# Two gate rows by a product, attention scores in two row halves, and the value product in four column groups, in a fused transformer kernel

## The chip, the cores and the metric

The kernel is one program on one core of a Trainium2 chip. The metric is device time in microseconds (us) of one execution. Its engines are TensorE (PE in the profile, with PEld for its weight loads), VectorE (DVE), ScalarE (ACT), GpSimd (POOL) and SyncE (SP), each with its own instruction stream, tied together by semaphores. TensorE runs at one of two clock levels, 1.2 or 2.4 GHz; the profile lists the level that was granted as a share of 2.4 GHz.

## The reference

A patch embedding, a causal attention layer with 16 heads, and a block with a mixture-of-experts attention (8 query heads, sharing keys and values) and a mixture-of-experts feed-forward (16 experts, two chosen for each token), over 64 sequences of 81 tokens of width 256:

```python
h = silu(patches @ W1 + b1) @ W2 + b2                     # 49 tokens of a sequence
h = concat([h, txt], axis=1)                              # and 32 text tokens: 81
q, k, v = split(layernorm(h) @ w_attn.T, 3)               # 16 heads of 16
att = softmax(q @ k.T / 4 + alibi + causal, axis=-1)      # 81 x 81 for each head
h = h + (att @ v) @ w_proj.T
h = h + ffn_block(layernorm(h))
...
gates = topk_gates(x @ ff_gate_w, 2)                      # in ffn_block, 16 experts
hid = relu(x @ w1[e] + b1[e])
out = sum_e (hid[e] @ w2[e]) * gates[e] + gates @ b2
```

## The kernel before

The work runs in 16 groups of four sequences (324 tokens). A loop body treats the attention layers of group g and, in between, the feed-forward of group g-1. That feed-forward is cut into 32 units (`UNITS`): "up" e computes expert e's hidden layer in six products of 324 columns, "down" e adds its output in six more. Each engine's program has its own `fill(n)`, which takes the next n units, and the units stand between the attention's steps at places that are written out by hand. Everything else also runs in the order in which it is written, engine by engine; an instruction that waits for a semaphore holds all that is behind it on its engine. The SP queue issues most transfers in the same manner.

The steps that the change touches, for each group:

- **Gate rows.** The 16 gates of each token are transposed by TensorE (`gates_transposed`), copied by ScalarE (`gates2_out`), written to DRAM by SP (`gates2_spread`) and read back spread over 128 partitions, one row for each expert, into a ring of three buffers. VectorE multiplies an expert's hidden layer by its row (`gated`, L1213); "up" 2 can only start on TensorE when `gated` of expert 0 is done.
- **Scores.** `s1_scores(b)` (L591) for sequence b: the eight heads of a 128-wide half of the queries are laid side by side in `q8`, each with zeros in the other heads' rows, so 12 products of 108 queries by 81 keys give all 16 heads. A product in float32 is two records in the trace, each with its own weight load. VectorE adds the bias and takes the maximum, GpSimd subtracts it, ScalarE takes the exponential.
- **Transposes of the weights of the softmax.** `p1_transposes` (L603) in three parts of four, each copied to SBUF by ScalarE (L902).
- **Value product.** `y1_product(b)` (L614): 16 products, one for each head, with the transposed softmax weights (81 x 81) as TensorE's stationary weights and 17 columns streaming: 16 of values and one of ones, whose result is the softmax's sum. VectorE takes the reciprocal of the 16 sums (L1275) and multiplies (L1276) into `y1`.
- **Turning it.** Eight transposes (L637) and two copies by ScalarE (L925) turn `y1` into `yT` for the projection (L645).

`s1` is double-buffered over sequences, and so are the PSUM banks `pa`: sequence b uses banks 2(b%2) and 2(b%2)+1, and its value product uses the second one.

## Time and profile before

| | |
|---|---|
| three runs | 2188.09, 2200.95, 2199.66 us; median 2199.66 us |
| profiled execution | 2214.2 us, span 2212.4 us |
| TensorE busy | 2064.2 us, 93% of the span |
| weight loads busy | 1794.8 us, 81% |
| VectorE, ScalarE, GpSimd busy | 1121.8, 790.2, 384.1 us |
| mean granted clock of TensorE | 0.919 of 2.4 GHz |

The profiled execution is one more run, a little longer than the three. Durations below come from it. A busy TensorE is not one at its peak: its records count as busy at either clock level, and while the columns of a small product wait for the next weights.

### The profile page before, as it was taken

How to read it: one execution, taken by the hardware profiler on the slowest of the kernel's cores; microseconds unless marked ns; L12 is line 12 of the kernel's file. 1: busy time of each engine (PE TensorE's matmuls, PEld its weight loads, DVE VectorE, ACT ScalarE, POOL GpSimd, SP SyncE). 2: the span in 40 equal slices, each digit the busy share in tenths (PEclk: the TensorE clock that was granted, in tenths of full speed). 3: DMA queues.
4: the chain of work that ended last, by engine and by line, in shares of the span. 5: the costliest groups of instructions: out<-in, count | busy, mean ns of one | idle time of the engine just before them, and what ended most of it. 6: DMA issues, size and time to landing. Idle time of an engine off the chain costs nothing.

```text
span 2212.4 us, 36670 instructions
## 1 busy us (share of the span) xinstructions
PE 2064.2 (93%) x13120; PEld 1794.8 (81%) x13120; DVE 1121.8 (51%) x3008; ACT 790.2 (36%) x1713; POOL 384.1 (17%) x342
## 2 busy tenths in 40 slices
PE   6889999999998999999999999999999999999997
PEld 5769888797887978879788887978879787787976
DVE  3445554644546445554555536445554555546544
ACT  2233433424333233333334333333333334334331
POOL 2012120311202012120221203112120121202110
PEclk8689999989899798999989999898999999999998
DMA  3222313122131222312223131222311223131222
GB/s 105 74 72 64 84 50 86 41 72 74 54 97 46 52 74 75 86 47 62 67 66 82 50 91 36 72 74 73 88 47 53 71 69 84 47 84 45 60 74 61
DMA packets 158654, 149.79 MB, mean 68 GB/s; under 512 B 71201, under 2 KB 146346, under 8 KB 154410
## 3 DMA queue, kind: packets, MB, share of 16 engines
q1 hardware_dynamic: 156586, 142.16, 23.3%
q10 hardware_dynamic: 1920, 5.31, 0.7%
q8 instruction: 136, 2.23, 0.4%
q14 instruction: 12, 0.10, 0.0%
HBM read 114.91 MB, written 32.51 MB: 67 GB/s over the span
## 4 chain that ended last, share of the span: by engine, by line
PE 80%; DMA 7%; DVE 6%; issue 3%; POOL 2%; SPq 1%; ACT 1%; DVEq 0%; ACTq 0%; POOLq 0%
PE pa L614 8%; PE pa L759 7%; PE pa L591 7%; PE pa L684 6%; PE pa L700 6%; PE p_acc L545 4%; PE pa L603 3%; PE pa L500 3%; PE p_up L533 3%; PE p_acc L547 3%; PE p_acc L548 3%; PE p_up L535 3%; PE p_up L534 3%; PE pa L512 3%; PE pa L720 2%
## 5 line engine op out<-in xcount | busy, mean ns | idle before, releaser
L872 ACT ACTIVATE hid_hi<-gated 128x324 fp32r<-128x324 f32 x256 | 121.1, 473 | 563.9 <-PE p_acc L548 404.9
L1213 DVE SCALAR_TENSOR_TENSOR gated<-p_up,ff_b,gate 128x324 f32<-128x324 f32 x256 | 141.4, 552 | 235.7 <-PE p_up L535 157.6
L533 PE MATMUL p_up<-xn_hi,w_hi 128*128 128x324 f32 x512 | 184.4, 360 | 38.9 <-DVE gated L1213 38.9
L591 PE MATMUL pa<-qeT,sr 128*108 128x81 f32 x1536 | 200.6, 296 | 21.1 <-issue 14.4
L591 PEld LDWEIGHTS pa<-qeT,sr 128*108 128x108 f32 x1536 | 192.2, 211 | 28.3 <-issue 20.5
L1061 POOL TENSOR_TENSOR scores_room<-scores_room,s2max 108x486 f32<-108x486 f32 x128 | 128.3, 1002 | 420.0 <-DVE s2max L1270 420.0
L545 PE MATMUL p_acc<-hid_hi,w_hi 128*128 128x324 f32 x512 | 193.2, 377 | 1.6 <-DVE hid_lo L1185 1.3
L614 PEld LDWEIGHTS pa<-ctxT,p1T 81*81 81x81 f32 x2048 | 187.6, 178 | 1.1 <-ACT p1T L902 0.8
L614 PE MATMUL pa<-ctxT,p1T 81*81 81x17 f32 x2048 | 187.6, 241 | 0.5 <-ACT p1T L902 0.5
L759 PE MATMUL pa<-turns,ctxT 128*108 128x256 f32 x768 | 175.2, 381 | 0.5 <-ACT ctxT L966 0.5
L1045 POOL TENSOR_TENSOR rstd<-vareps,neg_half 108x3 f32<-108x3 f32 (+1 forms) x48 | 48.5, 1010 | 695.9 <-DVE vareps L1130 410.5
L535 PE MATMUL p_up<-xn_lo,w_hi 128*128 128x324 f32 x512 | 168.7, 329 | 0.0
L534 PE MATMUL p_up<-xn_hi,w_lo 128*128 128x324 f32 x512 | 168.2, 328 | 0.0
L547 PE MATMUL p_acc<-hid_hi,w_lo 128*128 128x324 f32 x512 | 164.4, 321 | 0.0
L548 PE MATMUL p_acc<-hid_lo,w_hi 128*128 128x324 f32 x512 | 163.7, 320 | 0.0
L700 PE MATMUL pa<-krel,qeT 128*108 128x242 f32 x768 | 163.5, 369 | 0.0
L759 PEld LDWEIGHTS pa<-turns,ctxT 128*108 128x108 f32 x768 | 130.4, 173 | 35.7 <-issue 5.9
L1185 DVE SCALAR_TENSOR_TENSOR hid_lo<-gated,hid_hi 128x324 fp32r<-128x324 f32 x256 | 148.1, 578 | 16.4 <-ACT hid_hi L872 16.4
L700 PEld LDWEIGHTS pa<-krel,qeT 128*108 128x108 f32 x768 | 131.5, 173 | 27.2
L1071 POOL TENSOR_TENSOR sr<-sr,scores_room 108x486 f32<-108x486 f32 x48 | 57.7, 1202 | 551.5 <-DMA scores_room<-rel_scratch 551.4
L1320 DVE COPY sr<-pa 108x484 f32<-108x484 f32 x64 | 42.3, 662 | 206.4 <-PE pa L700 206.4
L684 PE MATMUL pa<-nT,turns 128*128 128x324 f32 x512 | 142.2, 436 | 0.0
(163 smaller groups left out, 3841.0 us busy)
## 6 DMA issues: line engine op xcount, KB each, us to landing
gate<-gate_scratch SPq DMA_DIRECT2D x256, 162.0 KB, 3.2
rel_scratch<-sr SPq DMA_DIRECT2D x64, 407.5 KB
turns<-moa_qw_in SPq DMA_DIRECT2D x16, 1024.0 KB, 7.0
turns<-moa_ow_in SPq DMA_DIRECT2D x16, 1024.0 KB, 4.8
xT<-x_in SPq DMA_DIRECT2D x16, 588.0 KB, 5.6
turns<-alibi_in SPq DMA_DIRECT2D x16, 410.1 KB
scores_room<-rel_scratch SPq DMA_DIRECT2D x128, 51.3 KB
out<-src ACTq DMA_DIRECT2D x16, 324.0 KB
```

What stands on the lines that cost most here:

```text
L533: mm(up, w1_hi[:, e, c, :], xn2_hi[:, c, :], start=(c == 0), stop=False)
L534: mm(up, w1_lo[:, e, c, :], xn2_hi[:, c, :], start=False, stop=False)
L535: last = mm(up, w1_hi[:, e, c, :], xn2_lo[:, c, :], start=False, stop=(c == DC - 1))
L545: mm(p_acc[m][:, 0:GT], w2_hi[:, e, cols], hid_hi[:, e % 2, :], start=(e == 0), stop=False)
L547: mm(p_acc[m][:, 0:GT], w2_lo[:, e, cols], hid_hi[:, e % 2, :], start=False, stop=False)
L548: last = mm(p_acc[m][:, 0:GT], w2_hi[:, e, cols], hid_lo[:, e % 2, :], start=False, stop=False)
L591: last = mm(pa[2 * (b % 2) + c][0:PT, i * T:(i + 1) * T], q8[:, c, b, i * PT:(i + 1) * PT], kT[:, c, b * T:(b + 1) * T], start=True, stop= ...
L614: last = mm(pa[2 * (b % 2) + 1][0:T, h * (HD1 + 1):(h + 1) * (HD1 + 1)], p1T[:, h * T:(h + 1) * T], v_aug[:, b, h, :], start=True, stop=True)
L684: last = mm(pa[i][:, 0:GT], moa_qw[:, c, e, :], nT[:, c, :], start=(c == 0), stop=(c == DC - 1))
L700: last = mm(pa[n % 4][0:PT, i * KW:(i + 1) * KW], qeT[:, b, (2 * j + i) * PT:(2 * j + i + 1) * PT], krel[:, b, :], start=True, stop=True)
L759: mm(dst, ctxT[:, e, t * TT:(t + 1) * TT], moa_ow[:, e, :], start=(e == 0), stop=False)
L1185: V.scalar_tensor_tensor(hid_lo[:, e % 2, :], gated[:, e % 2, :], 0.0, hid_hi[:, e % 2, :].bitcast(F32), ALU.max, ALU.subtract).then_inc(h ...
```

## The change

Five edits, made together.

- Gate rows 0 and 1 (`DIRECT`) no longer come from DRAM. TensorE multiplies the transposed gates by a constant that picks one expert and repeats it for 128 columns, into the bank `p_acc`, ahead of "up" 0 and "up" 1; ScalarE copies the result to the ring. Rows 2 to 15 still go through DRAM.
- The scores take the queries' rows in two halves of 64, each holding four heads. Products of the two halves alternate, on rows 0 to 63 and 64 to 127 of the array, into two banks. The count stays 12 for a sequence; `q8` is half as large, and so is the work that fills it. All of them now wait for VectorE's output of sequence b-2, where before the first six didn't; the two filler units between the parts of the second sequence's scores stand behind it.
- In the value product the values are now the stationary weights, 32 columns wide (two heads, one of which is zeros), and the 81 x 81 softmax weights stream. Four such products go to the four groups of 32 columns of the array, 16 in all, and 16 more have ones as weights, for the sums. The result is already turned, so the transposes and copies of `yT` are gone; VectorE takes the reciprocal of 162 sums in each of 128 partitions and writes `yT`. All 32 products wait for all three copies of L902.
- One filler unit moves from ahead of the second normalisation's transposes (`FILL_LN`) to the stretch after the relative scores (`FILL_S2`).
- The memset `ones()` before each group's value product now clears two 16-wide columns of zeros for each pair of heads, 1024 elements in each of 81 partitions, where it wrote 64 ones.

```diff
+HR = HC // 2
...
+HEADS = [c * HC + r * HR + j for r in range(2) for c in range(DC) for j in range(HR)]
...
-FILL_LN, FILL_S2 = 8, 3
+FILL_LN, FILL_S2 = 7, 4
...
-RING = 3
+RING, DIRECT = 3, 2
...
+        ones_pair = sb("ones_pair", [T, 4, HD1])
...
-        y1 = ctxT[0:T].rearrange("p e t -> p (e t)")[:, 0:NB * D].rearrange("p (b d) -> p b d", b=NB)
+        y_rec = ctxT[:].rearrange("p e t -> p (e t)")[:, 2 * NB * D:2 * NB * D + 2 * DC * T].rearrange("p (i m t) -> p i m t", i=2, m=DC)
...
+        v_pairs = ctxT[0:T].rearrange("p e t -> p (e t)")[:, 0:2 * NB * D].rearrange("p (n k d) -> p n k d", k=4, d=HD1)
...
-                    sp.wait_ge(g2T_act.sem, g2T_act.at(gb, 1))
+                    sp.wait_ge(g2_rows_act.sem, g2_rows_act.at(gb, 1))
                     sp.dma_start(gate2_dram.ap(), g2_rows[4 * EF:5 * EF, :]).then_inc(gate2_out.sem, 16)
                     sp.wait_ge(gate2_out.sem, gate2_out.at(gb, 16))
-                    for e in range(RING):
+                    for e in range(DIRECT, RING):
...
+                            if e < DIRECT:
+                                if e == 0:
+                                    pe.wait_ge(g2T_act.sem, g2T_act.at(gb, 1))
+                                mm(p_acc[e][:, 0:GT], expert_of[:, e:e + 1].broadcast_to((3 * EF, FH)), g2T[:, :],
+                                   start=True, stop=True).then_inc(gate_ps.sem, 1)
...
+                                pe.wait_ge(gate_act.sem, gate_act.at(gb, DIRECT))
...
-                def s1_scores(b, chunks):
-
-                    for c in chunks:
-                        if b == 0 and c == 0:
-                            pe.wait_ge(qk_act.sem, qk_act.at(g, 4))
-                        elif b == 0:
-                            pe.wait_ge(q8_pool.sem, q8_pool.at(g, 1))
-                        elif b == 1 and c == 0:
-                            pe.wait_ge(v_act.sem, v_act.at(g, 2))
-                            pe.wait_ge(ones_dve.sem, ones_dve.at(g, 1))
-                        elif c == 1 and b >= 2:
-                            pe.wait_ge(y1_dve.sem, y1_dve.at(g, b - 1))
-                        for i in range(NP):
-                            last = mm(pa[2 * (b % 2) + c][0:PT, i * T:(i + 1) * T], q8[:, c, b, i * PT:(i + 1) * PT],
-                                      kT[:, c, b * T:(b + 1) * T], start=True, stop=True)
-                        last.then_inc(s1_ps.sem, 1)
+                def s1_scores(b):
+
+                    if b == 0:
+                        pe.wait_ge(qk_act.sem, qk_act.at(g, 4))
+                        pe.wait_ge(q8_pool.sem, q8_pool.at(g, 1))
+                    elif b == 1:
+                        pe.wait_ge(v_act.sem, v_act.at(g, 2))
+                        pe.wait_ge(ones_dve.sem, ones_dve.at(g, 1))
+                    else:
+                        pe.wait_ge(y1_dve.sem, y1_dve.at(g, b - 1))
+                    for c in range(DC):
+                        for i in range(NP // 2):
+                            n = c * NP // 2 + i
+                            for r in range(2):
+                                half = slice(64 * r, 64 * r + 64)
+                                last = mm(pa[2 * (b % 2) + r][0:PT, n * T:(n + 1) * T], q8[half, c, b, i * PT:(i + 1) * PT],
+                                          kT[half, c, b * T:(b + 1) * T], start=True, stop=True)
+                                if n == NP - 1:
+                                    last.then_inc(s1_ps.sem, 1)
...
                 def y1_product(b):
-                    for h in range(NH):
-
-                        if h in (0, 5, 10):
-                            pe.wait_ge(p1T_act.sem, p1T_act.at(g, 3 * b + h // 5 + 1))
-                        if h == 0:
-                            pe.wait_ge(p1T_act.sem, p1T_act.at(g, 3 * b + 2))
-                        last = mm(pa[2 * (b % 2) + 1][0:T, h * (HD1 + 1):(h + 1) * (HD1 + 1)],
-                                  p1T[:, h * T:(h + 1) * T], v_aug[:, b, h, :], start=True, stop=True)
+                    into = pa[2 * (b % 2) + 1]
+                    for k in range(3):
+                        pe.wait_ge(p1T_act.sem, p1T_act.at(g, 3 * b + k + 1))
+                    for m in range(DC):
+                        for k in range(2):
+                            for j in range(HC // 2):
+                                h = m * HC + 2 * j + k
+                                n = HEADS.index(h)
+                                last = mm(into[32 * j:32 * j + 32, m * T:(m + 1) * T],
+                                          v_pairs[:, b * NH // 2 + h // 2, 2 * k:2 * k + 2, :].rearrange("p k d -> p (k d)"),
+                                          p1T[:, n * T:(n + 1) * T], start=(k == 0), stop=(k == 1))
+                    for m in range(DC):
+                        for k in range(2):
+                            for j in range(HC // 2):
+                                h = m * HC + 2 * j + k
+                                n = HEADS.index(h)
+                                last = mm(into[32 * j:32 * j + 32, (DC + m) * T:(DC + m + 1) * T],
+                                          ones_pair[:, 2 * k:2 * k + 2, :].rearrange("p k d -> p (k d)"),
+                                          p1T[:, n * T:(n + 1) * T], start=(k == 0), stop=(k == 1))
                     last.then_inc(y1_ps.sem, 1)
 
-                s1_scores(0, (0, 1))
+                s1_scores(0)
...
-                s1_scores(1, (0,))
-                fill(1)
-                s1_scores(1, (1,))
-                fill(1)
+                s1_scores(1)
+                fill(2)
...
-                        s1_scores(b + 2, (0, 1))
+                        s1_scores(b + 2)
...
                 pe.wait_ge(y1_dve.sem, y1_dve.at(g, NB))
-                for m in range(DC):
-                    for b in range(NB):
-                        last = nc.tensor.transpose(pa[m][:, b * T:(b + 1) * T], y1[:, b, m * 128:(m + 1) * 128],
-                                                   ident[0:T, 0:T])
-                    last.then_inc(yT_ps.sem, 1)
                 fill(1)
 
-                pe.wait_ge(yT_act.sem, yT_act.at(g, DC))
...
+                                act.wait_ge(gate_ps.sem, gate_ps.at(gb, e + 1))
+                                A_(gate[:, e, :], p_acc[e][:, 0:GT], ACT.Copy).then_inc(gate_act.sem, 1)
...
-                    A_(g2T[:, :], p_acc[1][0:3 * EF, 0:GT], ACT.Copy)
-                    A_(g2_rows[4 * EF:5 * EF, :], p_acc[1][4 * EF:5 * EF, 0:GT], ACT.Copy).then_inc(g2T_act.sem, 1)
+                    A_(g2_rows[4 * EF:5 * EF, :], p_acc[1][4 * EF:5 * EF, 0:GT], ACT.Copy).then_inc(g2_rows_act.sem, 1)
+                    A_(g2T[:, :], p_acc[1][0:3 * EF, 0:GT], ACT.Copy).then_inc(g2T_act.sem, 1)
...
-                for m in range(DC):
-                    act.wait_ge(yT_ps.sem, yT_ps.at(g, m + 1))
-                    A_(yT[:, m, :], pa[m][:, 0:GT], ACT.Copy).then_inc(yT_act.sem, 1)
...
-                V.memset(v_aug[:, :, :, HD1:HD1 + 1], 1.0).then_inc(ones_dve.sem, 1)
-
+                V.memset(v_pairs[:, :, 1:3, :], 0.0).then_inc(ones_dve.sem, 1)
+
+            V.memset(ones_pair[:, 1:3, :], 0.0)
+            V.memset(ones_pair[:, 0:4:3, :], 1.0)
...
+                                dve.wait_ge(gate_act.sem, gate_act.at(gb, e + 1))
+                            else:
+                                dve.wait_ge(gate2_in[e % RING].sem,
+                                            gate2_in[e % RING].at(gb, 16 * (e // RING + (e % RING >= DIRECT))))
...
-                    y = pa[2 * (b % 2) + 1][0:T, 0:NH * (HD1 + 1)].rearrange("p (h d) -> p h d", h=NH)
-                    step(g, V.reciprocal(y_rec[:, b % 2], y[:, :, HD1]))
-                    V.tensor_tensor(y1[:, b, :].rearrange("p (h d) -> p h d", h=NH), y[:, :, 0:HD1],
-                                    y_rec[:, b % 2].unsqueeze(2).broadcast_to((T, NH, HD1)), ALU.mult).then_inc(y1_dve.sem, 1)
+                    y = pa[2 * (b % 2) + 1][:, 0:2 * DC * T].rearrange("p (k m t) -> p k m t", k=2, m=DC)
+                    step(g, V.reciprocal(y_rec[:, b % 2], y[:, 1]))
+                    V.tensor_tensor(yT[:, :, b * T:(b + 1) * T], y[:, 0], y_rec[:, b % 2], ALU.mult).then_inc(y1_dve.sem, 1)
```

Left out are the declarations, the masks laid out for four heads, and the two constants.

TensorE's program at the start of a group, from the transpose of the gates (`gparts`) to the first filler unit (`p_up`); before:

```order
L562 MATMUL p_acc<-ident,gparts 80x108 x3
L586 ISA
L591 MATMUL pa<-qeT,sr 108x81 x6
L533 MATMUL p_up<-xn_hi,w_hi 128x324
L534 MATMUL p_up<-xn_hi,w_lo 128x324
L535 MATMUL p_up<-xn_lo,w_hi 128x324
```

and with the change:

```order
L571 MATMUL p_acc<-ident,gparts 80x108 x3
L593 ISA
L602 MATMUL pa<-qeT,sr 108x81 x12
L538 MATMUL p_acc<-g2T,expert_of 128x324
L542 MATMUL p_up<-xn_hi,w_hi 128x324
L543 MATMUL p_up<-xn_hi,w_lo 128x324
L544 MATMUL p_up<-xn_lo,w_hi 128x324
```

The second sequence's scores now stand whole ahead of the first unit, and the product that makes a gate row (`expert_of`) between them.

TensorE's program for one sequence in the first group, with what an instruction waits for, from the third part of the transposes (L603) over the value product (L614) to the scores of the sequence after next (L591); before:

```order
L603 MATMUL pa<-ident,scores_room 81x108 [waits p1T_act]
L603 MATMUL pa<-ident,scores_room 81x108 x3
L614 MATMUL pa<-ctxT,p1T 81x17 [waits p1T_act]
L614 MATMUL pa<-ctxT,p1T 81x17 x4
L614 MATMUL pa<-ctxT,p1T 81x17 [waits p1T_act]
L614 MATMUL pa<-ctxT,p1T 81x17 x4
L614 MATMUL pa<-ctxT,p1T 81x17 [waits p1T_act]
L614 MATMUL pa<-ctxT,p1T 81x17 x5
L591 MATMUL pa<-qeT,sr 108x81 x6
L591 MATMUL pa<-qeT,sr 108x81 [waits y1_dve]
L591 MATMUL pa<-qeT,sr 108x81 x5
```

and with the change:

```order
L615 MATMUL pa<-ident,scores_room 81x108 [waits p1T_act]
L615 MATMUL pa<-ident,scores_room 81x108 x3
L628 MATMUL pa<-p1T,ctxT 32x81 [waits p1T_act]
L628 MATMUL pa<-p1T,ctxT 32x81 x15
L636 MATMUL pa<-p1T,ones_pair 32x81 x16
L602 MATMUL pa<-qeT,sr 108x81 [waits y1_dve]
L602 MATMUL pa<-qeT,sr 108x81 x11
```

The wait for ScalarE's copies now holds the whole value product, the wait for VectorE (`y1_dve`) all 12 score products where it held six, and 32 products of 81 columns stand where 16 of 17 columns stood.

## Rows read from the trace of the kernel before

**Rows 1.** The page: busy time, share and instructions of each engine

```profile
PE 2064.2 (93%) x13120; PEld 1794.8 (81%) x13120; DVE 1121.8 (51%) x3008; ACT 790.2 (36%) x1713; POOL 384.1 (17%) x342
```

**Rows 2.** PE's longest waits: line, awaited: us in total, times, longest

```profile
PE pa L711 <- DVE sr L1339: 45.9, 19, 3.1
PE p_up L533 <- DVE gated L1213: 38.9, 16, 3.6
```

**Rows 3.** Chain that ended last, in time, start of a group

```profile
573.86 2.54 DMA gate_scratch<-g_rows
576.42 3.17 DMA gate<-gate_scratch
```

**Rows 4.** Windows over the scores-to-projection stretch of three groups; PEclk is the third-last column

```profile
174.40:215.30 40.90, 39.29 (x354) 38.83 (x353) 20.65 (x47) 14.59 (x31) 8.00 (x8) 0.87 0.26 82
...
569.90:617.50 47.60, 45.15 (x353) 44.80 (x354) 19.46 (x39) 14.64 (x30) 8.00 (x8) 0.76 0.24 71
...
2041.80:2082.40 40.60, 39.10 (x354) 38.54 (x353) 20.38 (x46) 15.04 (x31) 8.00 (x8) 0.88 0.26 65
```

**Rows 5.** The same view, short windows inside the second of these stretches

```profile
577.80:580.20 2.40, 0.00 (x0) 0.00 (x0) 0.58 (x2) 0.00 (x0) 0.00 (x0) 1.00 0.46 133
581.00:594.40 13.40, 13.40 (x79) 13.35 (x78) 6.14 (x11) 3.79 (x9) 3.00 (x3) 0.50 0.30 89
594.60:598.00 3.40, 3.40 (x43) 3.40 (x43) 0.96 (x2) 1.70 (x4) 0.00 (x0) 1.00 0.13 36
598.10:601.40 3.30, 3.30 (x21) 3.30 (x20) 1.80 (x4) 0.00 (x0) 0.00 (x0) 0.50 0.06 15
```

**Rows 6.** Timeline, PE and ACT: start, us from first start to last end, records

```profile
569.87 2.50 PE L591 MATMUL pa<-qeT,sr 128*108 128x81 f32 x24 [1.10 <-issue]
...
604.71 2.43 PE L614 MATMUL pa<-ctxT,p1T 81*81 81x17 f32 x32
...
604.91 0.53 ACT L902 ACTIVATE p1T<-pa 81x432 f32<-81x432 f32 x1 [0.66 <-PE pa L603]
```

**Rows 7.** Timeline, PE, products with few weight columns or few rows

```profile
647.46 0.73 PE L730 MATMUL p_up<-ident,gates 81*8 81x81 f32 x8
...
679.14 3.62 PE L759 MATMUL pa<-turns,ctxT 128*108 128x256 f32 x16
682.68 0.68 PE L760 MATMUL pa<-moa_ob,nT 8*108 8x256 f32 x2
683.29 0.87 PE L485 MATMUL pa<-ident,hT 128*108 128x128 f32 x6
```

**Rows 8.** Groups by line and shape: count, busy us, mean ns, idle before

```profile
L730 PE MATMUL p_up<-ident,gates 81*8 81x81 f32 x128 | 11.6, 234 | 0.0
...
L637 PE MATMUL pa<-ident,ctxT 81*128 81x81 f32 x128 | 18.9, 321 | 0.8 <-DVE ctxT L1276 0.8
...
L1337 DVE RECIPROCAL s2fac<-s2fac 108x6 f32<-108x6 f32 x64 | 11.5, 180 | 0.6
```

**Rows 9.** Timeline, DVE, after a value product

```profile
607.18 0.25 DVE L1275 RECIPROCAL y_rec<-pa 81x16 f32<-81x16 f32 x1 [1.52 <-PE pa L614]
607.46 0.42 DVE L1276 TENSOR_TENSOR ctxT<-pa,y_rec 81x256 f32<-81x256 f32 x1
```

**Rows 10.** Timeline, DVE and PE, the memset and the normalisation behind it

```profile
557.23 0.11 DVE L1110 MEMSET ctxT<- 81x64 f32 x1
...
559.86 1.06 DVE L1135 TENSOR_SCALAR normed_room<-moa_x,meanvar,rstd 108x256 f32<-108x256 f32 x3
...
561.28 0.72 PE L456 MATMUL p_up<-ident,normed_room 108*128 108x108 f32 x6
```

**Rows 11.** Timeline, DVE and PE, the moved unit's old place

```profile
625.20 1.06 DVE L1157 TENSOR_SCALAR normed_room<-h_res,meanvar,rstd 108x256 f32<-108x256 f32 x3
...
626.90 0.32 PE L533 MATMUL p_up<-xn_hi,w_hi 128*128 128x324 f32 x1
...
627.80 0.72 PE L456 MATMUL pa<-ident,normed_room 108*128 108x108 f32 x6
```

More of the change, by code:

```diff
@@ L113, in build @@
         ident = sb("ident", [128, 128])
-        head_of = sb("head_of", [128, HC])
+        head_of = sb("head_of", [128, HR])
         neg_half = sb("neg_half", [TT, 2 * NT])
@@ L191, in build @@
         g2T = sb("g2T", [3 * EF, GT], F32R)
+        expert_in = sb("expert_in", [3 * EF, DIRECT])
+        expert_of = sb("expert_of", [3 * EF, DIRECT], F32R)
         g2_rows = sb("g2_rows", [5 * EF, GT])
@@ L226, in build @@
         gate2_out = signal("gate2_out", 16)
-        gate2_in = [signal(f"gate2_in{i}", 16 * len(range(i, EF, RING))) for i in range(RING)]
+        gate2_in = [signal(f"gate2_in{i}", 16 * len([e for e in range(DIRECT, EF) if e % RING == i])) for i in range(RING)]
         ones_dve = signal("ones_dve")
@@ L288, in build @@
         xn2T_act = signal("xn2T_act", 2)
+        g2_rows_act = signal("g2_rows_act")
         g2T_act = signal("g2T_act")
+        gate_ps = signal("gate_ps", DIRECT)
+        gate_act = signal("gate_act", DIRECT)
         acc_act = signal("acc_act", DC)
@@ L848, in queries0 @@
                               ACT.Copy, scale=head_of[:, h:h + 1])
-                if heads[-1] == HC - 1:
+                if heads[-1] == HR - 1:
                     last.then_inc(qk_act.sem, 1)
@@ L1008, in body @@
                 if do_next:
-                    queries0(g + 1, range(2, HC))
+                    queries0(g + 1, range(2, HR))
                     keys(g + 1)
@@ L1030, in _ @@
             queries1(0)
-            queries0(0, range(HC))
+            queries0(0, range(HR))
             keys(0)
@@ L1051, in queries1 @@
                 for b in range(NB):
-                    last = nc.gpsimd.tensor_tensor(q8[:, 1, b].rearrange("p (h t) -> p h t", h=HC),
-                                                   q1[:, b * T:(b + 1) * T].unsqueeze(1).broadcast_to((128, HC, T)),
-                                                   head_of[:, :].unsqueeze(2).broadcast_to((128, HC, T)), ALU.mult)
+                    last = nc.gpsimd.tensor_tensor(q8[:, 1, b].rearrange("p (h t) -> p h t", h=HR),
+                                                   q1[:, b * T:(b + 1) * T].unsqueeze(1).broadcast_to((128, HR, T)),
+                                                   head_of[:, :].unsqueeze(2).broadcast_to((128, HR, T)), ALU.mult)
                 last.then_inc(q8_pool.sem, 1)
@@ L1294, in body @@
                     V.tensor_scalar(moa_qb[:, :], moa_qb[:, :], HD ** -0.5, None, ALU.mult)
+                    V.tensor_copy(expert_of[:, :], expert_in[:, :])
                     for b in range(NB):
@@ L1475 @@
         "ident": np.eye(128, dtype=np.float32),
-        "alibi": bias.astype(np.float32).swapaxes(0, 1).reshape(DC, NP, PT, T).transpose(2, 0, 1, 3).reshape(PT, DC, NP * T),
-        "head_of": np.repeat(np.eye(HC, dtype=np.float32), HD1, axis=0) * np.float32(HD1 ** -0.5),
+        "alibi": bias.astype(np.float32).swapaxes(0, 1).reshape(DC, 2, NP // 2, PT, T).transpose(3, 1, 0, 2, 4).reshape(PT, 2, NP * T),
+        "head_of": np.tile(np.repeat(np.eye(HR, dtype=np.float32), HD1, axis=0), (2, 1)) * np.float32(HD1 ** -0.5),
     }
+    arrays["expert_of"] = np.tile(np.eye(EF, dtype=np.float32)[:, 0:DIRECT], (3, 1))
     arrays = {name: np.ascontiguousarray(a) for name, a in arrays.items()}
```

15 lines of the change are left out of this document (5 added, 10 removed).

## The prediction

> **What bounds the kernel now.** The busy times first: TensorE is busy for 93% of the span, the next engine, VectorE, for 51% [rows 1]. So TensorE's own time and its waits set the end, and the others count where TensorE waits for them. Two waits are long: 45.9 us for the softmax factors of the second attention (L711 behind L1339) and 38.9 us in 16 waits for `gated` [rows 2]. The chain of waits says what the second one is: a write to DRAM of 2.54 us and a read back of 3.17 us, one after the other [rows 3].
>
> Then the clock. I cut the trace into the stretches from the first score product to the projection, one for each group. In the 15 that hold filler units they last 44.0 us on average, between 40.6 and 47.6; with c the clock column, 2(1 - c) of a stretch ran at the lower level of 1.2 GHz, which is 10.6 us of the first, 22.8 us of the longest and 15.2 us of the mean one [rows 4]. From the first to the longest, 12.2 us more at the lower level go with 6.7 us more of time: 0.55 us for each. So half clock takes 15.2 x 0.55 = 8.4 us of a mean stretch. Inside one stretch, the level is 1.00 while TensorE stands idle for the gate row, and 0.50 in the 13.4 us after it; it is 1.00 again while a value product runs and 0.50 right after that, with no idle time at all [rows 5]. In that value product, weights of 81 columns are loaded for 17 that stream.
>
> **The change part by part.** There are 64 sequences in 16 groups. Durations are at the upper level; the clock is a term of its own.
>
> *Gate rows.* The 38.9 us go: "up" 2 needs row 0, which now takes a product and a copy. The rows that still use DRAM are wanted by units that come later than the 5.7 us of the round trip. The two products stream 324 columns each, as a product of the units does, 0.32 us [rows 11]: 32 x 0.32 = 10 us. Sum -29 us.
>
> *Scores.* 24 records take (2.50 - 0.23)/23 = 99 ns each, 0.23 us being a last record's own length, as that of L730 [rows 6, 8]. L759 streams 256 columns in 216 ns [rows 7], two passes at 2.4 GHz; 81 columns are then 67.5 ns, so the loads of 108 weight columns set the pace here. A sequence costs 24 x 0.099 = 2.37 us. If the halves of the array work side by side, a pair takes the time of one product and this is halved: 64 x 1.18 = 76 us. If loads still go one after the other, nothing is won. No row shows two products at work on different rows. I take the -76 us, because the halves share neither rows nor banks.
>
> *Value product.* Before, 32 records take (2.43 - 0.23)/31 = 71 ns, 2.28 us for a sequence [rows 6]. After, there are 32 products of two records. The nearest row is L730, with 8 weight columns and the same 81 streaming: (0.73 - 0.23)/7 = 71 ns for a record, so the load is hidden and the streaming of 67.5 ns is what is left [rows 7, 8]. One after the other, 64 records cost 4.5 us, +143 us in all. Four groups fully at once would cost 1.14 us, -73 us. The two records of a product use the same columns and must follow each other, and the next product starts behind them, so only the second record of one group can run beside the first record of the next: 32 x 71 ns = 2.27 us, nothing gained or lost. I take that, 0 us.
>
> L730 reloads the same columns on the same rows under a running product. The Trainium skill ("TensorE: Matmul & The Clock Gate", Part 3) says that a weight load overlaps a running product only where the row groups differ; here all four column groups share their rows, and by that rule the 64 loads of 32 columns would lie bare, an estimate of 64 x 27 ns = 1.7 us for a sequence by its P/1.2. L730's pitch of 71 ns disagrees, and the measurement decides. On the other side, its "TensorEngine Tiling (Array Packing)", Key Properties, says that tiles load and multiply in parallel; no row here shows it.
>
> *Transposes of y1.* 18.9 us of TensorE go [rows 8]; the copies behind them had been covered by a unit. -19 us.
>
> *New waits.* (a) All of the value product now waits for the third copy of L902. That copy ended at 605.44, where the value product had started at 604.71 [rows 6]: 0.73 us, with the semaphore 0.75, 64 times, +48 us. (b) The scores of sequences 2 and 3 stand behind VectorE's output of sequences 0 and 1. The reciprocal of 6 elements takes 0.180 us, that of 16 takes 0.254 [rows 8, 9]: 7.4 ns for each more, where the multiplication of 256 takes 0.42 us in all. For 162 elements that makes 0.25 + 146 x 0.0074 = 1.33 us; at the multiplication's pace it would be 0.4. I take 1.33. With the multiplication of 162 (0.35) and the gaps seen between them (0.04, 0.03 and as much again), 1.85 us, in which TensorE has nothing else queued: 32 times, +59 us. With the cheap reciprocal it is 0.9 us, 30 us less. (c) After the fourth sequence one unit of 0.90 us (from 626.90 to 627.80 [rows 11]) covers half of this: +0.95 x 16 = +15 us. Sum +122 us.
>
> *Forms of tiles.* L760 uses 8 rows, its neighbours 128. The sixteen products ahead of it run at 216 ns and would be done at 682.60; it starts at 682.68, and its two records, 213 ns of streaming each, delay the next line to 683.29 [rows 7]. In and out cost 0.69 - 0.43 = 0.26 us. After the change about nine such edges in a group aren't under a wait: 9 x 0.13 = 1.2 us, 16 times, +19 us.
>
> *Memset.* From 64 to 1024 elements: 0.11 us becomes at least 0.11, at most 16 times that, 1.8. I take 0.9, the middle. The normalisation behind it ended at 560.92, TensorE came at 561.28 [rows 10], so 0.36 is covered: about 0.4 us, +6 us (0 to +21).
>
> *Moved unit.* At its old place VectorE was done at 626.26 and TensorE arrived at 627.80, 1.5 us later [rows 11]; a unit less leaves 0.6. At the new place it falls into the wait for L1339, 2.4 us on average [rows 2], whose chain of DMA, VectorE and GpSimd doesn't begin earlier: 15 x 0.9 = -14 us.
>
> *Clock.* Both things that stood ahead of the lower level go: the idle time for the gate row, and the 17-column products. But new idle time of 1.85 us comes twice in a group. The bounds are all of 15 x 8.4 = 126 us returned, and none. I take two thirds, because each new wait is shorter than the 2.4 us before, and what lies between them streams without pause: -84 us.
>
> Sum: -29 - 76 + 0 - 19 + 122 + 19 + 6 - 14 - 84 = -75 us. The profiled execution would go from 2214 to 2139 us; it is 14.5 us longer than the median of the three runs, so against 2199.66 I say **2125 us**. That this is faster rests on the clock: at the upper level alone, the new waits eat what the scores and the gate rows give.
>
> **The rivals.**
>
> *The value products go one after the other.* For it: the trace shows nothing in this kernel running side by side on TensorE, and float32 records are long. Against: they share no columns. +143 us gives 2268, slower. It decides from the point where 2048 products take 75 us more than I assume, 37 ns each, that is 108 ns for a product instead of 71. A milder form is that the products overlap and their weight loads lie bare: 81 columns take 71 ns in the old value product, 32 would take 28, 4096 loads +115 us, 2240. That is what the rule on row groups named above would do here.
>
> *The scores gain nothing*, since their pace is that of weight loads: +76 us gives 2201, no change. For it: the 99 ns per record is above the 67.5 of streaming.
>
> *The new waits hold the clock down as the old one did*: +84 us gives 2209, no change. For it: 2.4 us of idle time did it; against: 1.85 is less, and the rest of the stretch has become denser.
>
> *The change does more than I think*: four groups at once, 2125 - 73 = 2052, or the cheap reciprocal, 2125 - 30 = 2095.
>
> *Neither of the two tilings works side by side*: 2125 + 143 + 76 = 2344.
>
> **How the numbers follow.** A gain or loss of under 1% (22 us) I count as no change, since that is about what a measurement of this kernel can tell. My forecast, between 2085 and 2170 with the bounds of reciprocal and clock, gets 0.42; the serial value product 0.18, of which 0.03 for its milder form; the scores without gain 0.14; the low clock 0.11; four groups at once 0.11; neither tiling 0.04. Faster: 0.40 of the forecast, 0.11, and 0.03 from milder forms of the two middle ones, 0.54. The same: 0.20 from those two and 0.01, 0.21. Slower: 0.18, 0.04 and 0.03, 0.25. The range from 2055 to 2245 holds the forecast, the two middle cases, half of the fast one and the milder serial ones, about 8 in 10.
>
> **What would show it.** The wait of L533 for `gated` gone. The score products of a sequence within 1.2 us; a value product of 2.3 us (4.5 would be serial, 1.2 fully at once), each with idle time of 0.75 us before it that ends at ScalarE's L902. Twice in a group an idle time of 1.85 us before the scores, ended by VectorE, with a reciprocal of 1.3 us in it. A clock column of about 0.94 over these stretches, which would last about 40 us. The wait for L1339 shorter by 0.9 us. I am wrong if the reciprocal is cheap, if either tiling's records keep their pitch, or if the stretch shows the lower level as long as before.

## The result, and the profile after

The changed kernel takes 2138.56 us (median of 4 runs, 2134.17 to 2145.73), the kernel before, timed beside it, 2195.18 us (2188.09 to 2200.95). The ratio is 0.9747, with a 95% interval from 0.9702 to 0.9791: 56 us or 2.5% faster. I had said 2125 us, between 2055 and 2245, so 75 us less. The profiled execution took 2137.02 us, 77 us less than the profiled one before, which was itself 19 us longer than the median of 2195.18.

The busy times of the page, which answer to [rows 1]:

```profile
PE 1895.8 (89%) x15072; PEld 1590.6 (74%) x15072; DVE 1175.6 (55%) x3011; ACT 764.8 (36%) x1649; POOL 340.0 (16%) x342
```

TensorE runs 1952 instructions more and is busy 168 us less, but the span falls by only 77 us: more than half of what its work lost has come back as idle time. The longest waits of TensorE (line, awaited: us in total, times, longest) answer to [rows 2]:

```profile
PE pa L602 <- DVE yT L1297: 63.5, 32, 8.4
PE pa L628 <- ACT p1T L920: 40.2, 64, 0.7
PE pa L726 <- DVE sr L1360: 38.4, 17, 3.3
PE p_up L460 <- DVE normed_room L1152: 21.0, 16, 2.2
PE pa L676 <- ACT nT L947: 19.5, 16, 1.3
...
PE p_up L542 <- DVE yT L1297: 9.6, 15, 0.7
```

The wait for `gated` is gone. The scores (L602) wait for VectorE, the value products (L628) for ScalarE's third copy, as foretold. Two waits weren't foretold: L460 stood at 3.0 us before, L676 at 0.7.

One sequence in the timeline of TensorE (start, us from the first start to the last end, records, the idle time before), which answers to [rows 6], and VectorE in it, which answers to [rows 9]:

```profile
843.21 0.53 PE L615 MATMUL pa<-ident,scores_room 108*81 108x108 f32 x4
844.36 0.77 PE L628 MATMUL pa<-p1T,ctxT 81*32 81x81 f32 x32 [0.62 <-ACT p1T L920]
844.95 0.75 PE L636 MATMUL pa<-p1T,ones_pair 81*32 81x81 f32 x32
847.35 1.37 PE L602 MATMUL pa<-qeT,sr 64*108 64x81 f32 x24 [1.65 <-DVE yT L1297]
```

```profile
845.76 1.17 DVE L1296 RECIPROCAL ctxT<-pa 128x162 f32<-128x162 f32 x1 [1.40 <-PE pa L636]
846.97 0.33 DVE L1297 TENSOR_TENSOR yT<-pa,ctxT 128x162 f32<-128x162 f32 x1
```

The 24 score records of a sequence take 1.37 us in all, (1.37 - 0.23)/23 = 50 ns for each, where it was 99 [rows 6]. The 32 records of a half of the value product start 844.95 - 844.36 = 0.59 us apart from those of the other half: 18 ns for each. That is a quarter of the 71 ns of [rows 8], with all four column groups at work. The reciprocal takes 1.17 us (I had worked out 1.33), and the scores wait 1.65 (1.85).

Three of the 15 stretches from the first score to the projection, for [rows 4] (PEclk is the third-last column):

```profile
698.80:734.70 35.90, 29.40 (x476) 26.61 (x476) 23.27 (x42) 14.78 (x31) 8.00 (x8) 0.95 0.29 85
951.50:987.90 36.40, 29.38 (x476) 26.67 (x476) 23.27 (x42) 14.74 (x31) 8.00 (x8) 0.95 0.29 84
438.30:478.50 40.20, 33.69 (x475) 30.84 (x476) 22.54 (x40) 14.61 (x31) 7.99 (x8) 0.83 0.28 76
```

They are the shortest, one in between and the longest. The mean is 37.2 us with 6.4 us at the lower level, where it was 44.0 us with 15.2.

### The profile page after: what moved, and what is told of

It is laid out like the page before. It is cut to its first block, busy times and chain, and to the rows that moved or that the text cites. A ratio compares the mean times of both kernels' runs of the same rounds, so it can differ in the third digit from the quotient of the medians.

```text
span 2135.2 us, 40459 instructions
## 1 busy us (share of the span) xinstructions
PE 1895.8 (89%) x15072; PEld 1590.6 (74%) x15072; DVE 1175.6 (55%) x3011; ACT 764.8 (36%) x1649; POOL 340.0 (16%) x342
## 4 chain that ended last, share of the span: by engine, by line
PE 59%; issue 20%; DVE 12%; ACT 4%; DMA 2%; POOL 2%; SPq 1%; DVEq 0%; ACTq 0%; POOLq 0%
PE pa L715 7%; PE pa L699 7%; PE pa L602 5%; PE pa L615 4%; PE p_up L542 3%; PE p_acc L554 3%; DVE ctxT L1296 3%; PE pa L516 3%; PE p_up L543 3%; PE p_up L544 3%; PE pa L469 2%; PE pa L628 2%; PE pa L660 2%; PE p_acc L556 2%; PE p_acc L557 2%
## 5 line engine op out<-in xcount | busy, mean ns | idle before, releaser
L542 PE MATMUL p_up<-xn_hi,w_hi 128*128 128x324 f32 x512 | 181.9, 355 | 9.6 <-DVE yT L1297 9.6
L602 PE MATMUL pa<-qeT,sr 64*108 64x81 f32 x1536 | 105.4, 286 | 66.4 <-DVE yT L1297 63.5
L544 PE MATMUL p_up<-xn_lo,w_hi 128*128 128x324 f32 x512 | 163.7, 320 | 0.0
L602 PEld LDWEIGHTS pa<-qeT,sr 64*108 64x108 f32 x1536 | 93.1, 195 | 82.7 <-DVE yT L1297 69.8
L1288 DVE TENSOR_TENSOR scores_room<-pa,turns 108x486 f32<-108x486 f32 x128 | 84.2, 658 | 80.1 <-PE pa L602 80.1
L699 PEld LDWEIGHTS pa<-nT,turns 128*128 128x128 f32 x512 | 96.2, 190 | 39.6
```

Source lines behind the costliest of these rows:

```text
L542: mm(up, w1_hi[:, e, c, :], xn2_hi[:, c, :], start=(c == 0), stop=False)
L544: last = mm(up, w1_hi[:, e, c, :], xn2_lo[:, c, :], start=False, stop=(c == DC - 1))
L602: last = mm(pa[2 * (b % 2) + r][0:PT, n * T:(n + 1) * T], q8[half, c, b, i * PT:(i + 1) * PT], kT[half, c, b * T:(b + 1) * T], start=True, ...
L699: last = mm(pa[i][:, 0:GT], moa_qw[:, c, e, :], nT[:, c, :], start=(c == 0), stop=(c == DC - 1))
```

## The experiments

Each kernel was compared with the kernel before on the same chip; a single time stands where one run was enough. First the two tilings.

### Is it the four column groups? (e1)

The changed kernel, with the products of one column group behind one another:

```diff
-for m in range(DC):
-    for k in range(2):
-        for j in range(HC // 2):
...
+for j in range(HC // 2):
+    for part in range(2):
+        for m in range(DC):
+            for k in range(2):
+                pair = (ones_pair[:, 2 * k:2 * k + 2, :] if part else
+                        v_pairs[:, b * NH // 2 + h // 2, 2 * k:2 * k + 2, :])
...
```

> The changed kernel, with the value products in another order: all products of one column group follow one another, so that neighbours in the queue always share their columns. Theory: the four column groups work at once, which gives 17.6 ns for a record; then this order brings back 67 to 71 ns for a record, 4.5 us for a sequence instead of 1.1, 64 x 3.4 = +216 us, about 2355 us. Rival: the records became short for another reason (32 weight columns instead of 81), and the groups don't overlap: the pitch stays at 17.6 ns and the time at 2139 us. A third possibility, records of one group overlap in pairs: about 35 ns, +72 us, 2210 us.

Measured: 2295.07 us, 157 us more than the changed kernel. In the timeline the records of the first group and what follows:

```profile
1302.69 0.75 PE L631 MATMUL pa<-p1T,ctxT 81*32 81x81 f32 x8 [0.62 <-ACT p1T L915]
1303.28 0.51 PE L631 MATMUL pa<-p1T,ones_pair 81*32 81x81 f32 x5
1303.56 0.26 PE L631 MATMUL pa<-p1T,ctxT 81*32 81x81 f32 x1
1303.63 0.23 PE L631 MATMUL pa<-p1T,ones_pair 81*32 81x81 f32 x1
1303.66 0.23 PE L631 MATMUL pa<-p1T,ctxT 81*32 81x81 f32 x1
```

Eight records of one group take 0.75 us, (0.75 - 0.23)/7 = 74 ns each. Where one group ends and the next begins (from 1303.56 on) the records of both alternate at 30 to 70 ns. So a sequence takes 3.7 us, not the 4.5 of a row without seams, and the cost is 157 us, not 216. The same instructions in another order: the groups work at once, the rival falls.

### Is it the two halves of the rows? (e2)

```diff
-for c in range(DC):
-    for i in range(NP // 2):
-        n = c * NP // 2 + i
-        for r in range(2):
+for r in range(2):
+    for c in range(DC):
+        for i in range(NP // 2):
+            n = c * NP // 2 + i
```

> The changed kernel, with all score products of one row half before those of the other, so that neighbours in the queue share their rows. Theory: the two halves work at once, and 48 ns for a record is half of 97; then a sequence takes 2.3 us instead of 1.16, 64 x 1.16 = +74 us, about 2213 us. Rival: a weight load of 64 rows costs half of one of 128, and nothing overlaps: the pitch stays at 48 ns and the time at 2139 us. In between, the 67.5 ns that 81 streaming columns need: +29 us, 2168 us.

Measured: 2241.91 us, 103 us more than the changed kernel. A row of the timeline, and one stretch, with the clock column as above:

```profile
1276.59 2.19 PE L602 MATMUL pa<-qeT,sr 64*108 64x81 f32 x24 [1.65 <-DVE yT L1297]
```

```profile
1397.20:1441.90 44.70, 38.29 (x475) 35.48 (x475) 23.34 (x42) 15.06 (x31) 8.00 (x8) 0.81 0.25 68
```

A sequence takes 2.19 instead of 1.37 us, 64 x 0.82 = 52 us, less than the 74 expected since one seam overlaps here too. The other half is the clock: 17.0 us of this stretch are at the lower level (44.7 x 2 x 0.19), where the changed kernel has 3.4 to 6.8 in most. With neighbours on the same rows the pace of before is back, so the halves work at once. In this order neighbours also write to the same bank, which they don't in the changed kernel, and no run separates the two; that one bank alone doesn't force products apart is shown by the value products, which overlap within one.

### The gate rows alone (e3)

The kernel before with the product `expert_of` x `g2T`, the copy behind it and the waits on them, as in the diff of the change (ScalarE's two copies of the transposed gates change places too), and nothing else.

> The kernel before, with the first two gate rows made by a product and a copy and nothing else of the change. By the terms of the prediction, at the upper clock level: 38.9 us of waits for the gate row go and 10 us of products come, -29 us, ratio 0.987. Theory that the idle time for the gate row is what brings the lower level of TensorE's clock into the attention stretches: the 15.2 us at the lower level in a stretch fall to about 5, another -84 us, together -113 us, ratio 0.949. Theory that the value products with 17 columns bring it: the 15.2 us stay, ratio 0.987.

Measured: 2136.69 us, ratio 0.9711 [0.9652, 0.9769]. This one part gives as much as the whole change. Three of its stretches:

```profile
561.50:599.50 38.00, 37.99 (x354) 37.38 (x355) 19.23 (x39) 15.10 (x32) 8.01 (x8) 0.92 0.28 80
819.80:855.20 35.40, 35.33 (x355) 34.59 (x356) 19.40 (x40) 14.55 (x32) 8.00 (x8) 1.00 0.31 86
1073.90:1112.20 38.30, 38.29 (x355) 37.77 (x356) 19.16 (x38) 14.88 (x32) 8.00 (x8) 0.91 0.28 79
```

TensorE has practically no idle time in them. The mean stretch is 38.9 us with 8.1 us at the lower level: half of the 15.2 goes with the wait, the other half stays without one. Both theories were half right.

### All but the gate rows (e12)

```diff
-RING, DIRECT = 3, 2
+RING, DIRECT = 3, 0
...
```

The product, its constant and its copy go with it.

> The changed kernel with all three first gate rows read back from DRAM again, as in the kernel before; the two tilings, the new waits and the moved unit stay. The gate rows alone gave a ratio of 0.971 and the whole change 0.975. Theory: the rest of the change gives back what it wins (scores -74 us, value products -73, transposes -19 against waits of 40, 63 and 10 us, edges of tile forms, the memset and the moved unit), so this kernel runs as the one before, ratio 1.00, with about 15 us at the lower clock level in each attention stretch and the wait of 38.9 us for the gate row. Rival: the 17-column products lower the clock as well, and taking them away alone brings the upper level back: 0.975. A second rival: the waits for VectorE lower the clock by themselves, ratio 1.02.

Measured: 2166.75 us, ratio 0.9846 [0.9803, 0.9888], between theory and rival: by itself the rest of the change gains 1.5%.

```profile
PE p_up L538 <- DVE gated L1230: 23.3, 16, 2.7
```

```profile
574.10:613.20 39.10, 30.77 (x473) 28.18 (x473) 22.99 (x42) 14.27 (x29) 7.99 (x8) 0.91 0.29 86
```

The wait for the gate row is back, with 23.3 us where it was 38.9 (ScalarE's copy of the row now comes first; that this is why isn't tested), and still the stretch has only 7.0 us at the lower level (39.1 x 2 x 0.09), and the mean one 7.7. It has more idle time than before, 8.3 us (39.10 - 30.77) where the longest of before had 2.5 (47.60 - 45.15), and half the time at the lower level: idle time alone doesn't set the clock. So each half of the change alone takes off about half of the 15.2 us, 7.1 and 7.5, and both together only 8.8. The times go the same way: -63 and -34 us alone, -56 together. An estimate: the 5.8 us that don't add up are 15 x 5.8 x 0.55 = 48 us at the prediction's price, where 41 are missing.

### The moved unit (e4)

```diff
-FILL_LN, FILL_S2 = 7, 4
+FILL_LN, FILL_S2 = 8, 3
```

> The changed kernel with the filler unit back at its place before the second normalisation (8 and 3 units instead of 7 and 4). By the prediction's term the move won 14 us: the time would rise to about 2152 us. By the trace of the changed kernel the move costs: ScalarE's copies of the normalised tokens wait 19.5 us long for TensorE's gate logits in 16 groups, where they had not before, and the wait for the softmax factors fell only by 7.5 us: with the unit back 19.5 us of waits go and 7.5 come back, -12 us, about 2126 us, a ratio of about 0.969.

Measured: 2129.63 us, ratio 0.9682 [0.9647, 0.9717]; the interval overlaps that of the changed kernel, so that this is faster isn't shown by the time alone. The waits show the mechanism:

```profile
PE pa L726 <- DVE sr L1360: 44.8, 19, 3.5
```

L726 waits 6.4 us more, and the 19.5 us of L676 are down to 0.7. (The expectation has the wait of 19.5 us on ScalarE; it is TensorE that waits, for ScalarE's copies.) ScalarE copies the normalised tokens in the order of its own program, behind a ReLU that waits for `gated`, and VectorE makes `gated` behind its normalisation. With one unit less ahead of the copies, TensorE gets there first.

### The memset (e5)

```diff
 V.tensor_tensor(moa_x[:, 2, :], src[:, 2, :], pa[3][0:TT, 0:D], ALU.add).then_inc(moa_dve.sem, 1)
-if do_next:
-    ones()
...
 V.tensor_tensor(xn2_lo[:, :, :], xn2T[:, :, :], xn2_hi[:, :, :].bitcast(F32), ALU.subtract).then_inc(x2_dve.sem, 1)
+if do_next:
+    ones()
```

> The changed kernel with the memset of the zero halves of the value pairs (912 ns) put behind the split of the normalised tokens, where VectorE is idle for 0.92 us. Theory: where it stands now it pushes VectorE's normalisation into GpSimd's 3.7 us of query products, and the normalisation takes 1.88 us instead of 1.06; both go, the wait of 21.0 us in 16 groups falls to 3, -18 us, about 2120 us, ratio 0.967. The prediction had 6 us for it: about 2132. Rival: the wait is the memset's 0.9 us alone less the cover, and the normalisation stays long: 2128.

Measured: 2128.55 us, ratio 0.9661 [0.9617, 0.9706]; this interval overlaps too. First VectorE and GpSimd in the changed kernel, then the groups of the normalisation and the transposes behind it in this one (busy us, mean ns, idle before):

```profile
1190.56 0.91 DVE L1125 MEMSET ctxT<- 81x1024 f32 x1 [0.16 <-issue]
...
1193.91 1.88 DVE L1152 TENSOR_SCALAR normed_room<-moa_x,meanvar,rstd 108x256 f32<-108x256 f32 x3
...
1194.08 3.70 POOL L1067 TENSOR_TENSOR sr<-qeT,head_of 128x324 f32<-128x324 f32 x4 [0.20 <-ACT qeT L856]
```

```profile
L1152 DVE TENSOR_SCALAR normed_room<-moa_x,meanvar,rstd 108x256 f32<-108x256 f32 x48 | 17.4, 418 | 1.0 <-POOL rstd L1060 1.0
...
L460 PE MATMUL p_up<-ident,normed_room 108*128 108x108 f32 x96 | 12.2, 265 | 2.4 <-DVE normed_room L1152 2.4
```

One of the three instructions of the normalisation takes 418 ns here and 697 ns (mean) in the changed kernel, where it runs beside GpSimd's products:

```profile
L1152 DVE TENSOR_SCALAR normed_room<-moa_x,meanvar,rstd 108x256 f32<-108x256 f32 x48 | 30.8, 697 | 1.4 <-POOL rstd L1060 1.0
```

The wait of 21.0 us falls to 2.4: the memset cost 18.6 us, not the 6 of the prediction. The profiled run shows little of it in its time, 2135.54 us: its clock is 0.932, 290 us at the lower level (2 x 0.068 x 2133.7) where the changed kernel has 260.

### The reciprocal (e6)

```diff
-step(g, V.reciprocal(y_rec[:, b % 2], y[:, 1]))
+step(g, V.tensor_copy(y_rec[:, b % 2], y[:, 1]))
```

> The changed kernel, with the reciprocal of 162 elements replaced by a copy of them: the division of the first attention is left out. By the prediction's term for the new waits, the reciprocal costs 0.9 us more than a copy: the two waits of 1.65 us in a group before the scores fall to about 0.75, the one before the unit that follows the fourth sequence from 0.65 to nothing, 32 x 0.9 + 15 x 0.65 = -39 us, about 2100 us, ratio to before 0.957. Rival: the clock takes it back or the wait moves to the scores' other operands, no change, ratio 0.975. A second rival: these pauses are also what lowers the clock afterwards, and more than 39 us come back, ratio under 0.95.

Measured: 2084.07 us, ratio 0.9494 [0.9444, 0.9544]. The copy takes 326 ns where the reciprocal took 1170:

```profile
PE pa L602 <- DVE yT L1297: 35.8, 32, 6.6
```

28 us of this wait and the 9.6 us of L542 are gone, and with them 55 us. The clock took part: the profiled run, the shortest of the four, has 194 us at the lower level (2 x 0.047 x 2069.3) where the changed kernel has 260, and 10 of its 15 stretches have none. So the second rival holds, though the upper end of the interval lies a little above its 0.95.

### A unit into the wait (e7)

```diff
 y1_product(b)
+fill(1)
 if b + 2 < NB:
     s1_scores(b + 2)
-fill(1)
```

> The changed kernel with the down unit of 0.97 us queued ahead of the scores of the sequence after next, so that TensorE works while VectorE takes the reciprocal. Theory: of 1.65 us of waiting 0.7 are left, 32 x 0.97 = -31 us, and TensorE's clock stays up longer, as without the division (where 28 us of waits fewer came with 50 us less of time): 2085 to 2105 us, ratio 0.955. Rival: the clock doesn't follow: 2108 us, 0.961. A second rival: the scores now come later, and the softmax of that sequence is what TensorE waits for next: no change, 0.975.

Measured: 2081.77 us, ratio 0.9462 [0.9427, 0.9497].

```profile
PE pa L602 <- DVE yT L1297: 30.2, 32, 7.5
```

```profile
304.10:336.50 32.40, 28.15 (x475) 25.04 (x475) 23.86 (x42) 15.05 (x31) 8.00 (x8) 1.00 0.31 94
676.20:708.50 32.30, 28.05 (x475) 24.99 (x475) 23.92 (x42) 15.06 (x31) 8.00 (x8) 1.00 0.34 94
```

The wait falls by 33 us and the time by 57 (63 by the ratios), more than expected: in all 15 stretches the clock column is now 1.00. They last 32.4 us, 4.7 less than in the changed kernel, 71 us in 15; not all of it reaches the end, as outside them the time at the lower level grows from 164 us (260 - 15 x 6.4) to 191 (2 x 0.046 x 2081.5). The softmax wasn't late.

### Does a slow row of products lower the clock by itself? (e13)

The kernel of e7 with the serial scores of e2.

> The changed kernel with the down unit ahead of the scores (no time at the lower clock level in any of 15 attention stretches), and the score products in the serial order (which, with the waits of 1.65 us, had 15.1 us at the lower level in a stretch). Open is why the kernel with the gate rows alone has 8.0 us at the lower level in a stretch in which TensorE never waits. Theory: long rows of score products at a pace set by weight loads also bring the lower level: 5 us and more return in a stretch; with 64 x 0.85 = 54 us for the slower scores, 2083 + 54 + 15 x 5 x 0.45 = 2171 us or more. Rival: only the long waits matter, and this kernel has none in the stretch: no time at the lower level, 2137 us.

Measured: 2117.21 us, 35 us more than e7.

```profile
432.40:467.60 35.20, 30.95 (x475) 28.08 (x475) 23.89 (x42) 14.86 (x31) 8.01 (x8) 1.00 0.30 87
```

13 of 15 stretches stay at the upper level throughout: the rival holds. Its 54 us for the scores were too many: a stretch lasts 35.5 us where it was 32.4, 45 us in 15 (the seam again), and over the whole run e13 has 173 us at the lower level (2 x 0.041 x 2115.4) for the 191 of e7. The 17.0 us of e2 came of slow scores together with waits of 1.65 us, not of either alone. What holds half of the lower level in e3, where TensorE doesn't wait, is still open; of its work e13 lacks the 17-column products, the transposes of `y1` and scores on all 128 rows, and no run told these apart.

### Together (e8, e10, e11)

e8 has the edits of e4, e5 and e7. e10 adds the products with the ones ahead of those with the values, in another bank (`s` is a view of it), with a signal of their own:

```diff
-y1_ps = signal("y1_ps", NB)
+y1_ps = signal("y1_ps", 2 * NB)
...
-into = pa[2 * (b % 2) + 1]
+sums, into = pa[2 * (b % 2)], pa[2 * (b % 2) + 1]
...
-step(g, V.reciprocal(y_rec[:, b % 2], y[:, 1]))
+step(g, V.reciprocal(y_rec[:, b % 2], s))
+dve.wait_ge(y1_ps.sem, y1_ps.at(g, 2 * b + 2))
```

e11 queues the scores of sequence b + 2 behind the first transposes of b + 1 instead.

> The three edits of the changed kernel at once: unit back, memset later, down unit ahead of the scores. Alone they gave 0.968, 0.966 and 0.946 against 0.975 for the changed kernel: 14, 19 and 63 us less. Theory: they lie in different places and add up, -96 us, about 2040 us, ratio 0.931. Rival: part of each gain is the clock's, which can come back only once: the waits alone are worth 12 + 18 + 31 = 61 us, 2075 us, ratio 0.945.

> As the kernel with the three edits, and the products with the ones come ahead of those with the values, into another bank, so that the reciprocal starts while the value products run. Theory: the reciprocal starts 0.56 us earlier, and of about 0.7 us of waiting before the scores 0.15 are left: 32 x 0.55 + 15 x 0.55 = -26 us against the kernel with the three edits, and something from the clock. Rival: the multiplication now waits for the value products instead, and with the gaps around one more wait nothing is won: the same time.

> As the kernel with the sums first, but the scores of sequences 2 and 3 are queued behind the first two waves of transposes of the sequence before, 1.65 us after the value product, so that VectorE is done before TensorE comes to them. Theory: no wait is left there, 32 x 0.15 = -5 us at least. Rival: the softmax of that sequence (bias, maximum, subtraction and exponential, about 6 us from the last score product) starts 0.7 us later in TensorE's order and is not done when its transposes come, 4.4 us after the scores: TensorE waits up to 1 us there, 32 x 1 = +32 us.

Measured: e8 2034.74 us, ratio 0.9309 [0.9259, 0.9359]; e10 2022.21 us, 0.9257 [0.9208, 0.9306]; e11 2025.50 us, 0.9271 [0.9212, 0.9329]. The three edits add up (0.931 expected). The rival, that the clock's part comes back only once, falls: the stretches stay at the upper level, and outside them the lower level goes from the 191 us of e7 to 163 (2 x 0.040 x 2035.9). In e10 the scores wait less:

```profile
PE pa L727 <- DVE sr L1363: 47.9, 22, 3.5
PE pa L628 <- ACT p1T L921: 40.1, 64, 0.7
PE pa L602 <- DVE yT L1300: 19.5, 18, 8.3
```

Of 30.2 us in 32 waits 19.5 in 18 are left, 13.9 of them in the first group, which has no filler units, and the 9.6 us of L542 are gone; in time it is 12.5 us of the 26 hoped for. In e11 the wait is 16.2 us, TensorE waits no longer than in e10 for the softmax, and the stretches last 31.2 us as against 31.3: neither the gain nor the loss came, since outside the first group e10 had only 5.6 us of waits left there. e10, which e11 can't be told apart from, is 5% under the changed kernel; what TensorE waits for there is the third copy and the factors of the second attention.

## Why the prediction came out

The time came out near what I said, its terms didn't. One saved 70 us more than I had put down, and three, the clock, the moved unit and the memset, saved 35, 25 and 12 us less or cost as much more. That these cancel is luck. So is the fit of -77 to -75: the profiled run of before is 19 us above its median, and by the medians the change gains 57 us. The table takes starts to starts at the upper level, so that the edges of tile forms are in them; the earlier figures are from e3, where the scores and value products are those of the kernel before.

| Term | Predicted, us | Measured, us | From |
|---|---|---|---|
| gate rows | -29 | -26 | wait of 38.9 gone, products 13.2 |
| scores, value products, edges | -76 + 0 + 19 = -57 | -62 - 65 = -127 | 64 x (2.28 - 1.31), 64 x (2.28 - 1.27) |
| transposes of `y1` | -19 | -9 | 16 x 0.56 |
| new waits | +122 | +117 | 64 x 0.78, 32 x 1.72, 15 x 0.8 |
| memset | +6 | +18 | 21.0 - 3.0 |
| moved unit | -14 | +11 | 18.8 - 7.5 |
| fewer query copies | none | -12 | 14.4 - 2.5 |
| clock | -84 | -49 | the rest |
| sum | -75 | -77 | |

By the medians the rest, which is put down to the clock, would be 57 - 28 = 29 us instead of 49.

*Gate rows:* right, the wait and the price.

*Scores:* the mechanism was right (e2, but for the banks). From the start of a sequence's scores to that of what follows it was 2.28 us and is 1.31, edge included.

*Value product:* the step that failed is "the two records of a product use the same columns and must follow each other, and the next product starts behind them, so only the second record of one group can run beside the first record of the next". The runs show four groups fully at once, 18 ns, and 70 only where one group has the queue to itself (e1). I had taken it that a product held up behind its own group holds up the next; the seams of e1, where records of two groups alternate, show that it doesn't. What came was the rival that I had given 0.11, -73 us. The Trainium skill's "TensorEngine Tiling (Array Packing)", Key Properties, has it that tiles load and multiply in parallel, and these rows agree. Its "TensorE: Matmul & The Clock Gate", Part 3, lets a weight load overlap a running product only with other row groups: here all four column groups use the same 81 rows, and the measured pitch is 18 ns, less than the 27 that the prediction estimates for one bare load; the measurement decides.

*Transposes:* 18.9 us was busy time, part of it at the lower level and with the ends that overlap the next work; the place they took was 0.56 us.

*New waits:* (a) 0.62 us idle, 0.78 from start to start, 64 times (0.75 predicted); (b) 1.65 us, 1.72 more from start to start (1.85, though the terms named there add up to 1.82); (c) 0.65 to 0.8 (0.95). The reciprocal was 0.16 us cheaper than worked out from 6 and 16 elements. As a group they ate nearly all that the tilings won, as the prediction said of the upper level.

*Memset:* its length was right (912 ns for 0.9), the cover wasn't: I looked at what lay behind it on VectorE and not at what GpSimd does at the time to which the normalisation is pushed (e5).

*Moved unit:* the step that failed is that a unit less at the old place costs nothing since TensorE came 1.5 us after VectorE. It was ScalarE, with the copies that stand behind that unit's ReLU, that became late (e4). I followed two engines past the moved unit and not the third.

*Query copies:* overlooked. Four masked copies for eight take ScalarE from 57.5 to 30.3 us, and a wait that the page of before names without a cause is down to 2.5 us:

```profile
PE pa L591 <- issue: 14.4, 14, 1.4
```

It goes with the halved queries: e3, which keeps the eight copies, has 12.9 us of it, and e12, which has four, 3.1. GpSimd's share of this work is halved by the same edit, so that it is ScalarE's isn't shown.

*Clock:* -84 was mis-sized. The cores' clock goes from 0.919 to 0.939, that is from 2 x 0.081 x 2212.4 = 358 us at the lower level to 2 x 0.061 x 2135.2 = 260. At the prediction's 0.55 us for each that is 54, and 49 is what the sum leaves. I gave back two thirds of the attention stretches' 15.2 us; 8.8 of them went, 132 us in 15. But outside these stretches, where I had looked for no change, the lower level grew from 130 us to 164 (358 - 15 x 15.2 and 260 - 15 x 6.4), in the first and the last group among others: these last 146.1 us instead of 140.4, and 173.4 instead of 170.6. The rival that the new waits hold the clock down was partly true: e7 shows it, where 33 us less of waiting are 57 us less of time and no stretch has any of the lower level left.

That the change wins through the clock and the gate rows is what e3 and e12 show. That the rest is worth nothing, as e3's ratio beside the whole change's suggests, holds only with its waits in place and on top of the gate rows: without those waits (e7, e8) the tilings show.

## What to carry to other kernels

A tiling that makes TensorE's products shorter brings the engines behind it into the open: before taking the gain, look which of their results the queue now meets too early, and put independent work there, as one line did for 57 us here. When a unit or an instruction is moved, follow every engine that has a part in it, and ask what the others are doing at the time to which things shift. Time parts alone and together before adding up their gains, since two parts can return the same time at the lower clock.

## What the runs showed of the hardware

- Column groups of 32 with the same rows work fully at once, float32's two records included: 18 ns for a record of 81 columns with four groups in turn, 70 to 74 in one group; two halves of the rows in turn, 50 ns against 95. Where the queue holds long rows for each group, they still overlap at the seam.
- A score record with 64 rows, one behind the other, takes as long as one with 128 rows: a median of 95 ns from start to start in e2 and in e3.
- A reciprocal of 162 elements takes 1170 ns, a copy of them 326, a reciprocal of 16 elements 254 (mean of L1275 in the kernel before).
- VectorE's normalisation takes 697 ns for an instruction beside GpSimd's products and 418 without them.
- All 15 stretches of the changed kernel, with two waits of 1.65 us each, have some time at the lower level. With 0.81 us in place of these (e6) 5 of 15 have, with 0.57 us (e7) none. Without any wait, but with the 17-column products of before (e3), 14 of 15 have, which is not explained.
